# Last FFN of an eight-block network: experts' slots packed into 23 tiles of 128 rows, with the capacity search moved inside the tiles

## The chip, the cores and the metric

The kernel runs on one core of a Trainium2 chip. A core has five engines, each with its own instruction stream: TensorE (PE in the profile, its weight loads PEld), VectorE (DVE), ScalarE (ACT), GpSimd (POOL) and SyncE (SP, which here only issues DMAs). They wait for one another by semaphores. Sixteen DMA engines move data between HBM and the on-chip memory SBUF; TensorE writes to PSUM, which has eight banks. The metric is device time in microseconds.

## The reference

The network keeps a residual `x` of 8 x 128 tokens (T = 1,024) with 128 features, and runs four times an attention (or mixing) step and an FFN. The last FFN, the one that is changed, is a mixture of eight experts with two choices per token and a capacity of 320 tokens per expert:

```python
def _L3_ffn_ref(hidden_states, router_gate, gate_w, up_w, down_w):
    x = hidden_states.reshape(-1, H)                       # T=1024, H=128, I=512, E=8, K=2
    cap = int(CAPACITY_FACTOR * ((T * K + E - 1) // E))    # 320
    probs = jax.nn.softmax(x @ router_gate, axis=-1)
    topw, topi = jax.lax.top_k(probs, K)
    topw = topw / (topw.sum(-1, keepdims=True) + 1e-09)
    gates = jnp.zeros((T, E), x.dtype).at[jnp.arange(T)[:, None], topi].set(topw)
    top_g, tok_idx = jax.lax.top_k(gates.T, cap)           # each expert keeps its 320 largest gates
    xe = x[tok_idx]
    h = jax.nn.silu(jnp.einsum('ech,ehi->eci', xe, gate_w)) * jnp.einsum('ech,ehi->eci', xe, up_w)
    ye = jnp.einsum('eci,eih->ech', h, down_w) * top_g[..., None]
    out = jnp.zeros_like(x).at[tok_idx.reshape(-1)].add(ye.reshape(-1, H))
    return out.reshape(B, S, H)
...
x = x + jnp.tanh(g_ffn[3]) * _L3_ffn_ref(_layernorm(x, axis=-1), ...)
```

The second FFN is a mixture too: eight experts, one choice per token, no capacity, one up-projection with gelu.

## The kernel before

All matrices are float32. Each engine's program is one long hand-ordered list, attention streams and FFNs in the order of the network.

**The second FFN (F1 in the code)** works on packed tiles. Each token's expert and its rank among that expert's tokens give a row number; each expert's rows begin at a multiple of 128, so 15 tiles (`TILES1`) always suffice. VectorE makes a map from rows to tokens (`token_map`); POOL gathers each tile's 128 rows from a table in HBM by an indirect DMA (L628), six tiles ahead; SP reads the tile's expert from `expert_of` into a register (L467) and loads its 512 KB of weights (L468) into one of four buffers; TensorE transposes the rows (L1093), multiplies up (L1101) and down (L1109); ScalarE copies the transposed rows (L1435) and applies the gelu (L1441); VectorE copies the output out of PSUM (L2031); POOL sends it by an indirect DMA to each token's place in HBM (L633). TensorE starts the next tile's up before this tile's down. At the end SP loads the sums back (L473).

**The last FFN (F3)** is built otherwise. After the router (`route_f3`, gates ready at L1784) VectorE and TensorE search for each expert's threshold: gates are positive floats, so their bits order like integers, and 10 rounds of 3 bits each set eight trial thresholds (L1889), compare all gates with them (L1893), count with eight matmuls (L1066), and keep the largest trial that 320 gates reach (L1897, L1900). Ties at the threshold get a second count and a rank. From the kept tokens come slots, three tiles (128, 128, 64 rows) per expert, and `token_map` with 24 columns. Then `slot_mixture` goes expert by expert: three gathers (L657), three transposes (L1153), eight up-matmuls (16 instructions) of 320 columns (L1162), ScalarE's silu (L1476), VectorE's product (L2025), down in three row tiles (L1172), two copies (L2014, L2015) and three sends (L665). The weights of an expert (768 KB) are loaded once, those of experts 0 and 1 ahead of the fourth attention layer (L434, L438). Tokens dropped by the capacity have no slot; their places in `token_sums` are cleared early (L451, 1 MB). At the end SP loads the two halves of both choices' sums (L503), and ScalarE and VectorE weight them with `w_end` (L1490, L2049) and add.

Of the kernel before, what the change touches and what calls it, by code (L numbers as in the profile page):

```python
# [58 lines left out]
SLOT_TILES = [(i * P, min(P, CAP - i * P)) for i in range(-(-CAP // P))]  # L59
# [84 lines left out]
COLUMNS3 = E3 * len(SLOT_TILES)  # L144
ROW_TILES = 6

# [7 lines left out]
def flamingo(nc, a, out):  # L154
    ctx = ExitStack()
    with ctx:
# [3 lines left out]
        def sem(name):  # L160
# [18 lines left out]
        slot_base = misc[:, 8:16]  # L179
        token_1 = misc[:, 32:40]  # L180
        spare_token = misc[:, 40:40 + TILES1]
        count_row = const[:, 8, :]
        tile_starts = misc[:, 56:64]
        tile_number = misc[:, 64:64 + TILES1]
        partition = misc[:, 80:81]
        spare_sum = misc[:, 96:96 + COLUMNS3]
# [91 lines left out]
        w_up = w_all[:, :, 0:2 * HALF].rearrange("p e (c n) -> p e c n", c=2)  # L278
        w_dn = w_all[:, :, 2 * HALF:].rearrange("p e (k d) -> p e k d", d=D)
# [20 lines left out]
        x_slot = sb("x_slot", [P, 2, len(SLOT_TILES), D])  # L300
        tile_x = [x_slot[:, n % 2, n // 2, :] for n in range(ROW_TILES)]

        x_slot_t = kv[:, :, :].rearrange("p b d -> p (b d)")[:, 0:2 * CAP].rearrange("p (e c) -> p e c", e=2)
        y_slot = x_in[:, 0:2 * len(SLOT_TILES), :].rearrange("p (e t) d -> p e t d", e=2)
        y_tile = [y_slot[:, n % 2, n // 2, :] for n in range(4)]
        slots_of_tokens = sq[:, :, :].rearrange("p b d -> p (b d)").bitcast(BF16).rearrange("p (i k) -> p i k", k=P)
        tiles_of_tokens = xn[:, :, :].rearrange("p b d -> p (b d)").bitcast(BF16)[:, 0:4 * NB * COLUMNS3].rearrange("p (i v c) -> p i v c", v=2, c=COLUMNS3)
        in_tile = xn[:, :, :].rearrange("p b d -> p (b d)").bitcast(BF16)[:, 4 * NB * COLUMNS3:6 * NB * COLUMNS3].rearrange("p (i c) -> p i c", c=COLUMNS3)
        row_bits = sb("row_bits", [P, 2, 2 * NB], I32)
        tile_cmp = sb("tile_cmp", [P, TILES1, 8])  # L310
        spent = tile_cmp[:, :, :].rearrange("p t e -> p (t e)")
        number, empty = spent[:, 0:COLUMNS3], spent[:, COLUMNS3:2 * COLUMNS3]
        row_parts = spent[:, 2 * COLUMNS3:2 * COLUMNS3 + 4 * NB].rearrange("p (v i) -> p v i", v=2)
        gather_of = sb("gather_of", [P, COLUMNS3], I32)
        send_of = sb("send_of", [P, COLUMNS3], I32)
        w_end = sb("w_end", [P, 2 * NB])
        hid_s = hid[:, :, :, 0:CAP]
# [4 lines left out]
        w_tile = [w_all[:, 0, HALF:], w_all[:, 1, HALF:], spare_w[:, 0, :], spare_w[:, 1, :]]  # L322
        hid_t = hid[:, 0, 0:2, :].rearrange("p e (k t) -> p e k t", t=P)
        tiles = sb("tiles", [P, 6, 8])
        tile_expert = sb("tile_expert", [P, TILES1])
        expert_of = sb("expert_of", [P, TILES1], I32)
# [3 lines left out]
        token_sums = nc.dram_tensor("token_sums", [2 * T + COLUMNS3 * P, D], F32, kind="Internal").ap()  # L330
# [21 lines left out]
        up_loaded, down_loaded = ([sem(f"{name}{p}") for p in range(2)] for name in ("up_loaded", "down_loaded"))  # L352
# [9 lines left out]
        trial_ready, cmp_ready, cnt_ready, take_ready, thr_ready = (  # L362
            sem("trial_ready"), sem("cmp_ready"), sem("cnt_ready"), sem("take_ready"), sem("thr_ready"))
# [3 lines left out]
        slots_loaded, slot_ps, slot_t = [sem("slots_loaded0"), sem("slots_loaded1")], sem("slot_ps"), sem("slot_t")  # L367
# [16 lines left out]
        def _(sp):  # L384
# [46 lines left out]
            def weights_up(names, e, p, tiles):  # L431

                for c, name in enumerate(names[0:2]):
                    sp.dma_start(w_up[:, p, c, 0:tiles * P],  # L434
                                 a[name][bass.ds(e, 1), :, :].rearrange("o k n -> (o k) n")).then_inc(up_loaded[p], 16)
# [12 lines left out]
            while run % pieces:  # L448
                pieces += 1
# [61 lines left out]
        def _(pool):  # L511
# [158 lines left out]
            for e in range(3):  # L670
                slots(e)
# [1558 lines left out]
```

## Time and profile before

| | us |
|---|---|
| median of 3 runs | 685.32 (684.0 to 685.85) |
| the profiled execution | 686.89 |
| its span, first to last instruction | 685.1 |
| TensorE busy | 524.5 (77%) |
| VectorE busy | 357.3 (52%) |
| ScalarE busy | 252.2 (37%) |
| GpSimd busy | 164.9 (24%) |
| mean granted TensorE clock | 0.882 |

The profile is one execution. Times in its views count from the start of the span. The granted clock is that of TensorE as a share of its upper level of 2.4 GHz; 0.50 is the lower level of 1.2 GHz. A matmul's end is modelled from the pipeline, so that distances between starts tell more than single durations; a float32 matmul shows as two instructions.

### The profile page before, as it was taken

The numbers are of one execution on the slowest core, as the hardware profiler recorded it, in microseconds if no ns is written. First come the engines' busy times: TensorE is split into PE (matmuls) and PEld (weight loads), VectorE is DVE, ScalarE is ACT, GpSimd is POOL, SyncE is SP. The second block draws the span as 40 slices with busy tenths as digits, with TensorE's granted clock in tenths as the row PEclk, the third lists the DMA queues.
The fourth block names the chain that finished last, engine by engine and source line by source line (L and its number), as shares of the span: only waits on it lengthen the run. The fifth ranks groups of instructions, "written<-read, shape, count | busy, mean of one in ns | idle before, by whom it ended". The sixth has DMA issues, their size and how long they took to land.

```text
span 685.1 us, 12032 instructions
## 1 busy us (share of the span) xinstructions
PE 524.5 (77%) x4193; PEld 359.6 (52%) x4193; DVE 357.3 (52%) x1038; ACT 252.2 (37%) x508; POOL 164.9 (24%) x204
## 2 busy tenths in 40 slices
PE   3898999899899899799953883899947132199990
PEld 2565666666565556566543872566522021167770
DVE  4655676666545568766554113565543655523322
ACT  2255665454444532365621231455525000032221
POOL 3104162444211100020003652000000100257631
PEclk9999999999999999999975897899967555589995
DMA  8243213122223000223224774222100110024413
GB/s 233 64 124 63 68 43 76 35 62 48 49 49 104 2 1 0 63 63 75 51 61 129 209 228 134 62 56 62 41 1 0 30 33 0 13 75 136 143 54 101
DMA packets 69612, 48.70 MB, mean 71 GB/s; under 512 B 8370, under 2 KB 63412, under 8 KB 69556
## 3 DMA queue, kind: packets, MB, share of 16 engines
q1 hardware_dynamic: 65300, 42.18, 23.4%
q0 software_dynamic: 2496, 4.59, 2.6%
q10 hardware_dynamic: 1760, 1.19, 0.6%
q8 instruction: 33, 0.54, 0.3%
q14 instruction: 23, 0.19, 0.1%
HBM read 23.63 MB, written 5.44 MB: 42 GB/s over the span
## 4 chain that ended last, share of the span: by engine, by line
PE 60%; DVE 14%; issue 7%; DMA 7%; ACT 6%; POOL 4%; SPq 1%; DVEq 0%; ACTq 0%; POOLq 0%
PE bank L830 6%; PE bank L847 6%; PE bank L1162 6%; PE bank L849 5%; PE bank L859 5%; PE bank L815 4%; PE bank L783 3%; PE bank L1172 3%; PE bank L871 3%; PE bank L784 3%; ACT q_st L1309 2%; PE bank L1001 2%; PE bank L1101 1%; DMA hid<-in_w 1%; DMA w_all<-in_w 1%
## 5 line engine op out<-in xcount | busy, mean ns | idle before, releaser
L1323 ACT ACTIVATE probs<-bank 128x512 f32<-128x512 f32 x160 | 95.5, 597 | 104.5 <-PE bank L849 103.2
L1596 DVE TENSOR_REDUCE neg_max<-bank 128x4 f32<-128x512 f32 x160 | 107.2, 686 | 23.2 <-PE bank L830 21.5
L830 PE MATMUL bank<-k_blk,q_st 128*128 128x512 f32 x160 | 85.4, 539 | 6.8 <-issue 3.6
L847 PE MATMUL bank<-q_blk,k_st 128*128 128x512 f32 x160 | 81.1, 507 | 0.7 <-DVE max_t L1602 0.6
L849 PE MATMUL bank<-max_t,selm 128*128 128x128 bf16 x640 | 65.1, 226 | 0.0
L859 PE MATMUL bank<-probs,v_pad 128*32 128x128 f32 x1280 | 59.4, 282 | 4.3 <-ACT probs L1323 4.2
L849 PEld LDWEIGHTS bank<-max_t,selm 128*128 128x128 bf16 x640 | 37.2, 100 | 38.3 <-issue 37.3
L783 PE MATMUL bank<-qk_hi,sel 128*128 128x256 f32 x144 | 43.1, 322 | 12.6 <-POOL qk_lo L548 4.9
L859 PEld LDWEIGHTS bank<-probs,v_pad 128*32 128x32 f32 x1280 | 27.6, 108 | 28.6 <-ACT probs L1323 14.6
L562 POOL COPY v_pad<-v_st 128x128 f32<-128x128 f32 x32 | 11.4, 357 | 126.5 <-PE bank L859 115.2
L1162 PE MATMUL bank<-kv,w_all 128*128 128x320 f32 x128 | 40.8, 465 | 0.8 <-ACT kv L1467 0.6
L784 PE MATMUL bank<-qk_lo,sel 128*128 128x256 f32 x144 | 39.5, 297 | 0.0
L783 PEld LDWEIGHTS bank<-qk_hi,sel 128*128 128x128 f32 x144 | 29.7, 206 | 17.8 <-issue 15.6
L830 PEld LDWEIGHTS bank<-k_blk,q_st 128*128 128x128 f32 x160 | 32.1, 202 | 13.0 <-issue 5.0
L1602 DVE TENSOR_TENSOR max_t<-bank,max_t 16x128 bf16<-16x128 f32 x40 | 11.2, 280 | 52.3 <-ACT max_t L1329 51.9
L657 POOL DMA_INDIRECT x_slot<-table,gather_of x24 | 22.7, 946 | 57.9 <-DVE gather_of L1867 49.4
L847 PEld LDWEIGHTS bank<-q_blk,k_st 128*128 128x128 f32 x160 | 31.9, 199 | 7.9 <-issue 4.2
L2025 DVE TENSOR_TENSOR hid<-bank,probs 128x320 f32<-128x320 f32 x32 | 15.7, 491 | 38.7 <-ACT probs L1476 38.7
L1162 PEld LDWEIGHTS bank<-kv,w_all 128*128 128x128 f32 x128 | 23.8, 199 | 13.7 <-issue 3.8
L536 POOL TENSOR_TENSOR rstd<-ve,neg_half 128x2 f32<-128x2 f32 x12 | 8.4, 701 | 92.5 <-DVE ve L1517 92.5
L784 PEld LDWEIGHTS bank<-qk_lo,sel 128*128 128x128 f32 x144 | 29.8, 207 | 0.9
L1001 PE MATMUL bank<-x_t,w_all 128*128 128x512 f32 x64 | 30.0, 594 | 0.0
(326 smaller groups left out, 1015.1 us busy)
## 6 DMA issues: line engine op xcount, KB each, us to landing
q_blk<-q_st SPq DMA_DIRECT2D x160, 64.0 KB, 2.1
k_blk<-k_st SPq DMA_DIRECT2D x128, 64.0 KB, 2.0
w_all<-in_w SPq DMA_DIRECT2D x8, 512.0 KB, 4.6
hid<-in_w SPq DMA_DIRECT2D x7, 512.0 KB, 5.1
w_all<-in_g SPq DMA_DIRECT2D x8, 256.0 KB, 2.7
w_all<-in_u SPq DMA_DIRECT2D x8, 256.0 KB, 2.9
w_all<-in_d SPq DMA_DIRECT2D x8, 256.0 KB, 3.0
table<-x_row SPq DMA_DIRECT2D x6, 256.0 KB, 2.6
```

What stands on the lines that cost most here:

```text
L657: pool.indirect_dma_start(x_slot[0:n, p, t, :], None, table3, bass.IndirectOffsetOnAxis(ap=gather_of[0:n, col:col + 1], axis=0)).then_inc( ...
L783: pe.matmul(cut, sel[:, 2 * which * NG + g, :], pair(qk_hi[:, which, :, :]), start=True, stop=False)
L784: m = pe.matmul(cut, sel[:, (2 * which + 1) * NG + g, :], pair(qk_lo[:, which, :, :]), start=False, stop=True)
L815: pe.matmul(dst[:, :].rearrange("p (g k) -> p g k", g=NG), ident_b[:, :], mask_of(q, transposed), start=True, stop=False, skip_group_check ...
L830: pe.matmul(dst[:, :], q_st[:, q.e, g, :], k_blk[:, q.e, g, :], start=not mask, stop=True, skip_group_check=True).then_inc(s_ready, 1)
L847: pe.matmul(dst[:, :], k_st[:, q.u.k % 2, q.e, g, :], q_blk[:, q.e, g, :], start=not mask, stop=False, skip_group_check=True)
L849: m = pe.matmul(dst[:, j * P:(j + 1) * P], selm[:, QUAD * g + j, :], max_t[:, q.e, :], start=False, stop=True, skip_group_check=True)
L859: m = pe.matmul(PV[32 * j:32 * j + 32, g * P:(g + 1) * P], v_pad[:, q.e, QUAD * g + j, :], probs[:, g, j * P:(j + 1) * P], start=True, sto ...
L1001: m = pe.matmul(bank[2 * c + p][:, :], w0[:, e, c, :], x_t[:, th * HALF:(th + 1) * HALF], start=True, stop=True)
L1162: m = pe.matmul(bank[2 * c + k % 2][:, 0:CAP], w_up[:, p, c, f], x_slot_t[:, p, :], start=True, stop=True)
L1323: act.activation(probs[:, g, :], SHIFT[g % 2][:, :], ACT.Exp, scale=q.u.layer.scale).then_inc(exp_done, 1)
L1596: dve.tensor_reduce(neg_max[:, q.e, QUAD * g:QUAD * (g + 1)], SCORE[g % 2][:, :].rearrange("p (h k) -> p h k", h=QUAD), AX_X, ALU.max, neg ...
```

## The change

Both choices of every token get a row, whether or not the capacity keeps it, so that the map needs no threshold: 2,048 rows, packed per expert into 23 tiles of 128 (`TILES3`). The last FFN then runs like the second: tile by tile, the expert from a register, but with gate and up weights, silu and product, and with 768 KB of weights per tile in two DMAs (512 KB and 256 KB) into one of six buffers. SP loads tiles 0 and 1 at once when the experts are known, tiles 2 to 5 when the gather of two tiles earlier has landed, and each further tile when the tile six before it is done. The search's rounds are laid into tiles 1 to 11: VectorE's half behind the output copy, TensorE's count between the next tile's transpose and the last tile's down. A token that the capacity drops gets weight 0 in `w_end`, so its row is computed and then not used. The clearing DMA and the early loads of two experts' weights are gone. The routing operations of the second FFN move into `tile_slots`, shared by both. Cut to its core:

```diff
# SP
-            sp.dma_start(flat, acc[:, :, :]...broadcast_to([P, pieces, run // pieces])).then_inc(cleared, 16)
...
-            for p in range(2):
-                weights_up(w_f3, p, p, F3.tiles)
-                weights_down(w_f3, p, p, F3.tiles)
             attention(THIRD)
...
-            with sp.Fori(1, E3 // 2) as i:
-                expert(i, 0)
-                expert(i, 1)
+            sp.wait_ge(experts_ready, 2)
+            for j in range(TILES3):
+                if j >= 6:
+                    sp.wait_ge(tile_y, TILES1 + j - 5)
+                if 2 <= j < 6:
+                    sp.wait_ge(tile_loaded[j - 2], 16 * turn(F3, j - 2, ROW_TILES))
+                e = sp.value_load(expert_of[0:1, j:j + 1], min_val=0, max_val=E3 - 1)
+                for dst, cut in ((w3_up, slice(0, 2 * HALF)), (w3_down, slice(2 * HALF, 3 * HALF))):
+                    sp.dma_start(dst[j % 6], a["w3"][bass.ds(e, 1), :, cut].rearrange("o k n -> (o k) n")).then_inc(w3_loaded[j % 6], 16)
# POOL: the gathers and sends of the second FFN, now for both
+            def tile_traffic(blk, tiles, nth):
+                pool.wait_ge(gather_ready, nth)
+                for j in range(ROW_TILES):
+                    gather(blk, j)
+                pool.wait_ge(send_ready, nth)
+                for j in range(tiles):
+                    if j + ROW_TILES < tiles:
+                        gather(blk, j + ROW_TILES)
+                    send(blk, j)
# TensorE
+            def search(j):
+                if 2 <= j < 2 + ROUNDS:
+                    count_trials(j - 2)
+                if j == ROUNDS + 2:
+                    count_flags(bank[7], 3).then_inc(tie_ps, 1)
+                if j == ROUNDS + 3:
+                    ranks(4)
+            def gated_mixture():
+                def up(j):
+                    n, p = j % 6, j % 2
+                    pe.wait_ge(w3_loaded[n], 32 * (j // 6 + 1))
+                    pe.wait_ge(tile_t, TILES1 + j + 1)
+                    wait(pe, product_ready, j - 1)
+                    for c in range(2):
+                        for k in range(n_k):
+                            at = c * HALF + k * P
+                            m = pe.matmul(bank[2 * c + p][:, k * P:(k + 1) * P], w3_up[n][:, at:at + P], x_slot_t[:, p, 0:P], start=True, stop=True)
+                        m.then_inc(up_ps if c else gate_ps, 1)
+                def down(j):
+                    pe.wait_ge(product_ready, j + 1)
+                    pe.wait_ge(tile_done, TILES1 + j - 1)
+                    for k in range(n_k):
+                        m = pe.matmul(bank[4 + p][:, 0:D], hid_t[:, p, k, :], w3_down[n][:, at:at + D], start=k == 0, stop=k == n_k - 1)
+                    m.then_inc(tile_y, 1)
+                rows_of(F3, 0)
+                for j in range(TILES3):
+                    up(j)
+                    if j + 1 < TILES3:
+                        rows_of(F3, j + 1)
+                    search(j)
+                    if j > 0:
+                        down(j - 1)
+                down(TILES3 - 1)
-            capacity_counts()
-            token_map(2 * NB, COLUMNS3)
-            slot_mixture()
+            tile_counts(2)
+            token_map(2 * NB, TILES3)
+            gated_mixture()
# ScalarE
+            tile_rows_t(F3, 0)
+            for j in range(TILES3):
+                act.wait_ge(gate_ps, j + 1)
+                wait(act, product_ready, j - 1)
+                act.activation(silu[:, j % 2, :], bank[j % 2][:, :], ACT.Silu).then_inc(gated, 1)
+                if j + 1 < TILES3:
+                    tile_rows_t(F3, j + 1)
# VectorE
-                dve.memset(thr[:, :], 0).then_inc(thr_ready, 1)
-                with dve.Fori(0, ROUNDS) as i:
...
-                token_map(2 * NB, COLUMNS3, spare_sum)
+                link(dve.memset(thr[:, :], 0))
+                tile_slots(F3, both)
+                token_map(2 * NB, TILES3, spare_sum)
+            def search(j):
+                if 2 <= j < 2 + ROUNDS:
+                    finish_round(j - 2)
+                if 1 <= j < 1 + ROUNDS:
+                    start_round(j - 1)
...
+            def gated_mixture():
+                for j in range(TILES3):
+                    p = j % 2
+                    dve.wait_ge(gated, j + 1)
+                    dve.wait_ge(up_ps, TILES1 + j + 1)
+                    dve.wait_ge(tile_y, TILES1 + j - 1)
+                    dve.tensor_tensor(hid_t[:, p, :, :], bank[2 + p]..., silu[:, p, :]..., ALU.mult).then_inc(product_ready, 1)
+                    if j > 0:
+                        tile_out(F3, j - 1)
+                    search(j)
+                tile_out(F3, TILES3 - 1)
```

In `start_round` are the trials and the comparison (L1889 and L1893 of before), in `finish_round` the threshold's two operations (L1897 and L1900). Tiles 12 to 14 hold the ties and `w_end`. The host stores gate, up and down weights of an expert side by side in `w3`.

## Rows read from the trace of the kernel before

**Rows 1.** Chain of waits in the last FFN's routing: start us, us, what.
```profile
557.91 0.22 DVE rt L1784
...
582.00 0.28 DVE thr L1900
...
587.36 0.18 DVE row_bits L1850
...
592.54 0.19 DVE gather_of L1867
...
598.63 1.00 PE bank L1153 x3
```

**Rows 2.** Engine table of the last FFN's products: window, us, busy (instructions) per engine, clock, DMA.
```profile
604.80:668.60 63.80, 62.50 (x334) 45.76 (x332) 19.53 (x45) 16.61 (x38) 34.36 (x36) 0.99 0.36 106
```

**Rows 3.** Timeline at the end of the last FFN's products.
```profile
665.57 3.04 PE L1172 MATMUL bank<-w_all,hid 128*128 128x128 f32 x24 [1.10 <-issue]
...
674.30 0.38 SPq L503 DMA_DIRECT2D acc<-token_sums  x1
```

**Rows 4.** Timeline of the second FFN, from routing to its second tile.
```profile
360.51 0.20 DVE L1818 CAST flags_b<-rt 128x64 bf16<-128x64 f32 x1
...
364.12 0.17 DVE L1850 TENSOR_SCALAR row_bits<-row_of 128x8 int32<-128x8 int32 x1
...
367.38 0.17 DVE L1867 CAST gather_of<-tile_cmp 128x15 int32<-128x15 f32 x1
...
371.39 0.45 PE L1093 MATMUL bank<-const,x_slot 128*128 128x128 f32 x1 [2.56 <-DMA x_slot<-table,gather_of]
...
375.29 2.05 PE L1101 MATMUL bank<-kv,w_all 128*128 128x128 f32 x8 [0.73 <-ACT kv L1435]
```

**Rows 5.** Timeline of the second FFN, later tiles and the end.
```profile
383.93 1.16 PE L1101 MATMUL bank<-kv,w_all 128*128 128x128 f32 x8
...
403.72 1.16 PE L1101 MATMUL bank<-kv,hid 128*128 128x128 f32 x8 [1.02 <-DMA hid<-in_w]
...
405.78 1.13 PE L1101 MATMUL bank<-kv,w_all 128*128 128x128 f32 x8
...
406.85 1.06 PE L1109 MATMUL bank<-hid 128*128 128x128 f32 x8
...
407.83 1.16 PE L1101 MATMUL bank<-kv,w_all 128*128 128x128 f32 x8
...
412.40 1.11 PE L1109 MATMUL bank<-hid 128*128 128x128 f32 x8
...
416.89 1.93 SPq L473 DMA_DIRECT2D acc<-tile_sums  x4
```

**Rows 6.** Timeline of one of the ten search rounds.
```profile
566.72 0.61 PE L1066 MATMUL bank<-trials_b,ones_b 128*128 128x64 bf16 x8 [1.79 <-DVE trials_b L1893]
567.36 0.22 DVE L1897 SCALAR_TENSOR_TENSOR reached<-bank,trial 128x64 f32<-128x64 f32 x1 [0.70 <-PE bank L1066]
567.62 0.27 DVE L1900 TENSOR_REDUCE thr<-reached 128x8 f32<-128x64 f32 x1
...
568.36 0.69 DVE L1893 TENSOR_TENSOR trials_b<-rt,trial 128x512 bf16<-128x512 f32 x1
```

**Rows 7.** Engine table of four stretches; busy columns PE, PEld, DVE, ACT, POOL.
```profile
371.00:379.00 8.00, 6.42 (x27) 5.81 (x28) 0.00 (x0) 3.09 (x6) 4.72 (x5) 0.50 0.62 181
...
383.90:403.70 19.80, 15.12 (x119) 13.79 (x119) 2.27 (x8) 5.36 (x14) 13.85 (x15) 1.00 0.87 240
...
558.00:570.00 12.00, 3.04 (x40) 2.26 (x40) 6.97 (x21) 0.00 (x0) 0.00 (x0) 0.50 0.00 0
...
598.60:604.80 6.20, 5.55 (x12) 3.38 (x13) 0.49 (x1) 2.16 (x3) 4.65 (x5) 0.50 0.19 48
```

**Rows 8.** DMA queues from 364 to 412 us: packets, MB, share of 16 engines.
```profile
q1 hardware_dynamic: 2160, 7.87, 53.0%
q0 software_dynamic: 864, 1.77, 15.1%
```

More of the change, by code:

```diff
@@ L58 @@
 TILES1 = (T + E1 * (P - 1)) // P
-SLOT_TILES = [(i * P, min(P, CAP - i * P)) for i in range(-(-CAP // P))]
+TILES3 = (2 * T + E3 * (P - 1)) // P
 GATE_BITS, DIGIT = 30, 3
@@ L299, in flamingo @@
         row_f = sb("row_f", [P, NB])
[L300 to L305, printed above, removed]
+        x_slot = sb("x_slot", [P, ROW_TILES, D])
+        tile_x = [x_slot[:, n, :] for n in range(ROW_TILES)]
@@ L1910, in route_f3 @@
-                link(dve.tensor_tensor(equal, gate, limit, ALU.is_equal))
-                dve.wait_ge(tie_ps, 3)
-                link(dve.tensor_tensor(fits, logits, quota[:, :].unsqueeze(1).broadcast_to([P, NB, 8]), ALU.is_lt))
-                link(dve.tensor_tensor(equal, equal, fits, ALU.mult))
-                link(dve.tensor_tensor(chosen, chosen, equal, ALU.add))
-                weights = wts[:, :, :]
-                link(dve.tensor_tensor(weights, gate, chosen, ALU.mult))
-                dve.tensor_scalar(flags_b[:, :, :], weights, 0.0, None, ALU.is_gt).then_inc(tie_flags, 1)
@@ new lines, in search @@
+                if j == ROUNDS + 3:
+                    dve.wait_ge(tie_ps, 4)
+                    link(dve.tensor_tensor(fits, logits, quota[:, :].unsqueeze(1).broadcast_to([P, NB, 8]), ALU.is_lt))
+                    link(dve.tensor_tensor(equal, equal, fits, ALU.mult))
+                    link(dve.tensor_tensor(chosen, chosen, equal, ALU.add))
+                if j == ROUNDS + 4:
+                    both = rt[:, 3:5, :].rearrange("p c (b e) -> p c b e", e=8)
+                    held = rt[:, 5:7, :].rearrange("p c (b e) -> p c b e", e=8)
+                    weights, total = wts[:, :, :], rt[:, 8, 0:2 * NB]
+                    link(dve.tensor_tensor(weights, gate, chosen, ALU.mult))
+                    link(dve.tensor_tensor(held, both, weights.unsqueeze(1).broadcast_to([P, 2, NB, 8]), ALU.mult))
+                    link(dve.tensor_reduce(total.rearrange("p (c b) -> p c b", c=2), held, AX_X, ALU.add))
+                    dve.tensor_scalar(w_end[:, :], total, tgs[:, 7:8], None, ALU.mult).then_inc(end_ready, 1)
```

390 lines of the change are left out of this document (123 added, 267 removed).

## The prediction

> **What bounds the kernel now.** I read the chain of waits first, from the point where the last FFN's gates are known. The gates are finished at 558.13 us (557.91 + 0.22). The next 24 us are the capacity search: its last reduction ends at 582.28. Then the kept tokens get their slots (to 587.36), the map from slots to tokens is made (587.36 to 592.73), three gathers land, and TensorE transposes the first rows at 598.63 [rows 1]. So 40.5 us pass between gate and first row, and TensorE does no product in them. The engine table for the products that follow shows the other kind of limit: TensorE is busy 62.50 of 63.80 us at granted clock 0.99 [rows 2], with experts of 320 rows each, so whatever is added to its matmuls there lengthens the stage. The products end at 668.61 (665.57 + 3.04) and the sums are loaded back from 674.30 on [rows 3]. Products take 598.63 to 668.61, 70.0 us; the way back 5.7 us; the last 10.8 us to 685.1 (two loads, weighting, output) stay as they are.
>
> The change is easy to price because the second FFN already has this form: 15 packed tiles of 128 rows, weights chosen by a register. Its rows are the nearest ones for nearly everything added.
>
> **From gates to the first tile.** The 10 rounds and the tie handling leave this stretch. What stands in their place is `tile_slots`, then the same `token_map`. In the second FFN `tile_slots` took from 360.51 to 364.12, 3.6 us, with 64 flags and 15 tiles [rows 4]. Here five of its operations handle twice the flags or 23 tiles; at 0.06 us more each I take 3.9. Add 0.25 for clearing the threshold first. The map has 16 columns of tokens as before and 23 tiles where there were 24, so 5.4 us [rows 1]. In the second FFN the row indices were ready at 367.55 and the first tile was transposed at 371.39, 3.85 us later, with two weight loads in flight as there will be here [rows 4]; only one gather has to land, not three. Sum: 0.25 + 3.9 + 5.4 + 3.85 = 13.4 us against 40.5: **27.1 us saved**. Bounds: 26.5 if the index work grows with the elements, 28 if it does not grow at all.
>
> **The products, TensorE's side.** A tile needs eight matmuls up (gate and up, 128 columns each), one transpose, four down. In the second FFN, where nothing was waited for, four up and a transpose took 405.78 to 406.85, 1.07 us, and four down 406.85 to 407.83, 0.98 us [rows 5]. A tile here is 1.07 + 2 x 0.98 = 3.03 us, and 23 of them 69.7. That is close to the 70.0 of before although 23 x 128 = 2,944 rows are computed, not 8 x 320 = 2,560.
>
> The search's counts come on top. One round's eight small matmuls took 0.61 us [rows 6] at granted clock 0.50 [rows 7]; half of it at the upper level, 0.31, ten times is 3.1; the tie counts 0.4. The start costs too. Before, the first 6.2 us of the products ran at granted clock 0.50, and in the second FFN the first 8 us did [rows 7], where four matmuls took 2.05 us [rows 4] and not 0.98. I take 6.2 us at half speed, 3.1 lost. TensorE also stands empty while the first two tiles' transposes pass through ScalarE: from 371.39 to 375.29 only 2.05 of 3.9 us were the first tile's matmuls [rows 4], so 1.85 less the 0.15 that the sum has already, 1.7. 69.7 + 3.1 + 0.4 + 3.1 + 1.7 = **78.0 us if TensorE sets the pace**; 75 if the clock rises at once.
>
> **What must stay beside it.** The rounds' VectorE work is priced at nothing because TensorE's matmuls cover it. A round is two operations of 0.22, a reduction of 0.27 and the trials' comparison of 0.69, 1.4 us [rows 6], some 1.5 with the links between them. VectorE can start it about 0.4 us into a tile, after copying the last tile's output out, and TensorE asks for the trials after its eight up-matmuls and the transpose, 2 x 0.98 + 0.1 = 2.06 us into the tile. 0.4 + 1.5 = 1.9, so it just fits. Behind the waiting counts stand the down-matmuls of the tile before; if the cover failed wholly, 10 tiles would each pay about 1.5 us. VectorE's whole tile is 0.69 for the product (the trials' 128x512 as nearest row), 2.27 / 8 = 0.28 for the copy [rows 7] and 1.5: 2.5 of 3.3. ScalarE had 5.36 us in eight of the second FFN's tiles, 0.67 each, and POOL 13.85 us for 15 indirect DMAs, 0.92 each [rows 7]; POOL issues two per tile, 1.85 plus gaps, and 46 in all where it had 48. The weights of the gates (`w_end`) are ready at tile 14 of 23 and wait for nothing.
>
> **The products, the DMA side.** This is the disputed cost. Weights were read once per expert, 8 x 768 KB = 6.3 MB; now once per tile, 18.1 MB, and each tile also gathers and sends 64 KB: 917 KB per tile. Over the second FFN's stage the queue of weights moved 7.87 MB in 53.0% of the 16 engines' 48 us and the indirect queue 1.77 MB in 15.1% [rows 8], that is 309 GB/s and 244 GB/s if they were busy always. A tile would then take the engines 2.54 + 0.54 = 3.1 us. TensorE wants one per 3.03 (3.3 with a round). So the two run nearly level. Tiles 0 and 1 are loaded during the map; 21 remain: 21 x 3.1 = 65 us at full share, 71 at a share of 0.92, 75 at the 0.87 that the second FFN reached between 383.90 and 403.70 [rows 7], then about 2 us to land and 3.9 us for the last tile's matmuls. That gives 71, 77 and 81 us for the stage. Six buffers, not four, let SP keep more loads in flight than there, which speaks for the higher shares; near-equal rates always cost something, so I take **80 us** for the stage, 10.0 more than before, with 75 and 92 as bounds (92 is a share of 0.75).
>
> The Trainium skill (DMA: Bandwidth & Descriptors, section Bandwidth) puts the limit for a core's reads from HBM at about 358 GB/s. An estimate from it is 2.56 us per tile; then TensorE alone would set the stage at 78.0 and the kernel would come out 2 us faster than I say. The rows above stay nearer 300 GB/s, and I go by them.
>
> **End and the rest.** Before, the last expert's three sends follow one another behind the last product, 5.7 us to the first load of sums [rows 3]. In the second FFN the last down-matmuls ended at 413.51 and the load was issued at 416.89, 3.4 us [rows 5]: one send. **2.3 us saved**. SP loses seven issues elsewhere (six early weight loads before the fourth attention layer, the 1 MB clear); at the 0.38 us of a like issue [rows 3] that is at most 2.7 us, but SP is not in the chain in either place, so I take 0. SP's own loop now issues two loads per tile, 0.76 us by the same row, and reads one register, beside 3 us of matmuls.
>
> **Sum.** 685.1 - 27.1 + 10.0 - 2.3 = 665.7 us of span, 19.4 less. The profiled execution took 686.89 us for its 685.1 of span and lies 1.6 above the median of 685.32; taken from the median, the forecast is **666 us**.
>
> **The rivals.**
> - *The weights set the pace.* In the second FFN eight tiles passed from 383.93 to 403.72 [rows 5], 2.47 us for each 512 KB, TensorE waiting for the load before most of them. If only that pace holds, a tile of 768 KB takes 3.7 us: 21 x 3.7 + 2 + 3.9 = 83.8 us of stage, 669.8 us in all; at a share of 0.75, 678. For it: the engines were already 0.87 busy there [rows 7]. Against: two more buffers, and loads need not wait for the tile just finished. Chance 0.30.
> - *The search is not covered.* The margin of about 0.15 us per tile turns out negative and the counts wait a full round: 10 x 1.5 = 15 us, 681 us. A partial miss of 0.3 us per tile costs only 3. Chance of the full form 0.05.
> - *Slower: the clock falls back.* If waiting for weights brought TensorE to the lower level, a tile would be 3 x 2.05 + 0.4 = 6.5 us [rows 4], and a whole stage of such tiles 150 us: 735 us. It decides from six tiles on: 6 x 3.5 = 21 us eats the gain of 19.4. Against it, between 383.90 and 403.70 the granted clock stayed 1.00 although TensorE was busy only 15.12 of 19.80 us [rows 7]; here it would idle less. Chance 0.04. By the Trainium skill (TensorE: Matmul & The Clock Gate, section on HAM oscillation) a kernel with few rows per weight tile went back to the low clock at every wait for its weights; the trace of the second FFN does not bear that out.
> - *The gain is larger.* The stage is TensorE's 75 to 78 us and the removed DMAs give a little: 660 to 663. Chance 0.15.
>
> **How the numbers follow.** The forecast case (stage 78 to 82 us, 664 to 668 us) has chance 0.46. The range runs from 658 (stage 75, all bounds good, the removed issues paying) to 678 (share 0.75), which leaves out the uncovered search, the clock and worse. A measurement of this kernel tells differences over about 0.3%, 2 us. No change would need a stage of 99 us, a share of 0.70 or less: 0.02 of the weights' chance goes to same for that, the clock's 0.04 is slower, and all else ends faster, 0.94.
>
> **What would show it.** The first transpose of the last FFN near 571.5 us (right within 1). The products from there 78 to 82 us, TensorE busy almost throughout at clock 1.00 after some 6 us; waits for the weights below 3 us in total if TensorE sets the pace, over 6 if the rival holds, with DMA shares of 0.9. No wait of the counts for the trials above 0.1 us. The last down-matmul to the load of sums 3.4 us. The forecast is wrong if the first row comes late, if the tiles run at more than 3.6 us in the second half of the stage, or if the clock leaves its upper level.

## The result, and the profile after

The changed kernel took **659.34 us** (median of 4 runs, 657.06 to 661.38); the kernel before took 685.59 us beside it (4 runs, 684.0 to 686.98). The ratio is 0.9578 with an interval of 0.9532 to 0.9624, so the change saves 4.2%, between 3.8 and 4.7. Times the median of before that is 656.4 us (653.2 to 659.6). The forecast was 666: faster, as said, but by 26 to 29 us (26.2 by the medians, 28.9 by the ratio) and not 19, and 656.4 lies just under the low end of 658, though its interval reaches into the range. One stage holds nearly the whole difference. (Where a kernel below has an execution more than 1.5% slower than its fastest, once each in a5 and b1, the median counts it and the ratio leaves it out.)

The profiled execution after took 661.38 us, the slowest of its four, with a span of 659.6. Its gates are finished at 560.02, 1.9 us later than before. That is scatter ahead of the change: the fourth attention layer took 86.83 us in this execution and 84.07 before, and in another execution of the same changed kernel it took 84.16 (table of stages, below).

**From gate to first row.** VectorE's timeline:

```profile
559.80 0.23 DVE L1706 TENSOR_TENSOR rt<-rt 128x64 f32<-128x64 f32 x1
...
564.10 0.17 DVE L1780 TENSOR_SCALAR row_bits<-row_of 128x16 int32<-128x16 int32 x1
...
569.23 0.18 DVE L1797 CAST gather_of<-rope_t 128x23 int32<-128x23 f32 x1
```

And TensorE's, where the products begin:

```profile
572.87 0.48 PE L1046 MATMUL bank<-const,x_slot 128*128 128x128 f32 x1 [4.11 <-DMA x_slot<-table,gather_of]
573.80 3.44 PE L1090 MATMUL bank<-kv,w_all 128*128 128x128 f32 x16 [0.46 <-ACT kv L1373]
```

These answer to [rows 1] and [rows 4]. The threshold's clearing and the slots take 4.25 us (560.02 to 564.27), the map 5.14 (to 569.41), the gather and its landing 3.46: 12.84 us where the kernel before needed 40.5.

**The products.** They run from 572.87 to 645.50, 72.6 us where the forecast had 80. The engine table by stretch answers to [rows 2] and [rows 7] (busy time and count of PE, PEld, DVE, ACT, POOL, then clock, DMA share, GB/s):

```profile
566.00:574.00 8.00, 1.65 (x18) 1.13 (x19) 3.02 (x7) 0.60 (x2) 2.95 (x3) 0.50 0.51 176
574.00:582.00 8.00, 7.54 (x54) 7.34 (x55) 2.41 (x5) 2.94 (x6) 4.27 (x5) 0.83 0.85 264
...
590.00:598.00 8.00, 8.00 (x82) 7.57 (x81) 5.46 (x16) 1.85 (x5) 4.39 (x6) 1.00 1.03 384
...
606.00:614.00 8.00, 8.00 (x82) 7.57 (x81) 5.27 (x16) 1.75 (x4) 4.40 (x6) 1.00 0.91 296
...
622.00:630.00 8.00, 8.00 (x74) 8.00 (x73) 3.89 (x11) 2.62 (x6) 5.55 (x7) 1.00 1.00 313
```

The clock rises 4 us into the stage and stays at 1.00. Beside matmuls that never pause, the weight loads (PEld) fill 7.57 of 8 us while the search runs and 8.00 of 8 once it is over: from then on TensorE has no idle moment. From 582 to 630 us the DMA engines are 0.90 to 1.03 busy, and yet TensorE does not wait for weights. Waits of TensorE's weight loads from 572 to 646 us (total, times, longest), all of them:

```profile
PEld bank L1046 <- DMA x_slot<-table,gather_of: 4.2, 1, 4.2
PEld bank L1018 <- DVE trials_b L1827: 1.9, 9, 0.2
PEld bank L1090 <- issue: 1.4, 2, 0.7
```

The first stands ahead of the first row. Nothing names the weights. SP's queue shows the other side:

```profile
SPq L468 <- PE bank L1099: 20.0, 14, 1.7
```

Fourteen times SP waits for TensorE to leave a buffer before it can issue the next load: all six then hold weights or are being loaded. Together the two views say that the loads wait for the matmuls and not the reverse; SP's waits alone would not, since in the second FFN of the kernel before SP waited for TensorE too (11 times, 21.2 us in all, from 364 to 412 us) while TensorE waited for loads. The queues from 555 to 640 us answer to [rows 8]:

```profile
q1 hardware_dynamic: 6624, 18.09, 63.6%
q0 software_dynamic: 1344, 2.76, 11.7%
```

A tile after the search, in the timeline from 618 to 626 us:

```profile
619.23 1.95 PE L1090 MATMUL bank<-kv,hid 128*128 128x128 f32 x16
...
621.02 0.27 PE L1046 MATMUL bank<-const,x_slot 128*128 128x128 f32 x1
...
621.13 1.06 PE L1099 MATMUL bank<-w_all,hid 128*128 128x128 f32 x8
...
622.02 1.95 PE L1090 MATMUL bank<-kv,hid 128*128 128x128 f32 x16
```

From start to start: up 1.79, transpose 0.11, down 0.89, a tile **2.79 us** where the forecast said 3.03. A tile with a round, from 600 to 607 us:

```profile
600.06 1.95 PE L1090 MATMUL bank<-kv,hid 128*128 128x128 f32 x16
600.33 0.29 DVE L1934 COPY x_in<-bank 128x128 f32<-128x128 f32 x1 [0.79 <-PE bank L1099]
600.53 0.21 DVE L1833 SCALAR_TENSOR_TENSOR reached<-bank,trial 128x64 f32<-128x64 f32 x1
...
601.35 0.69 DVE L1827 TENSOR_TENSOR trials_b<-rt,trial 128x512 bf16<-128x512 f32 x1
...
601.84 0.27 PE L1046 MATMUL bank<-const,x_slot 128*128 128x128 f32 x1
602.09 0.29 PEld L1018 LDWEIGHTS bank<-trials_b,ones_b 128*128 128x128 bf16 x8 [0.22 <-DVE trials_b L1827]
...
603.31 1.95 PE L1090 MATMUL bank<-kv,hid 128*128 128x128 f32 x16
```

3.25 us, 0.46 more. The counts wait 0.2 us for the trials: VectorE copies the last output first, then does the round, and finishes 1.98 us into the tile (602.04 - 600.06), while TensorE asks after 1.9.

**The end** answers to [rows 3] and the last rows of [rows 5]:

```profile
644.34 1.16 PE L1099 MATMUL bank<-kv,hid 128*128 128x128 f32 x8
...
646.34 0.97 POOL L607 DMA_INDIRECT token_sums<-x_in,send_of  x1 [0.30 <-issue]
648.69 0.39 SPq L476 DMA_DIRECT2D acc<-token_sums  x1
```

From 645.50 to 648.69 it is 3.19 us, where the forecast had 3.4 and the kernel before 5.7.

### The profile page after: what moved, and what is told of

It is laid out like the page before. It is cut to its first block and busy times, and to the rows that moved or that the text cites. A ratio compares the mean times of both kernels' runs of the same rounds, so it can differ in the third digit from the quotient of the medians.

```text
span 659.6 us, 12624 instructions
## 1 busy us (share of the span) xinstructions
PE 524.0 (79%) x4432; PEld 375.7 (57%) x4432; DVE 359.6 (55%) x1041; ACT 254.8 (39%) x514; POOL 164.5 (25%) x202
## 5 line engine op out<-in xcount | busy, mean ns | idle before, releaser
L601 POOL DMA_INDIRECT x_slot<-table,gather_of x38 | 36.8, 969 | 54.1 <-issue 30.0
L1934 DVE COPY x_in<-bank 128x128 f32<-128x128 f32 x38 | 11.1, 292 | 52.8 <-PE bank L1066 40.3
L607 POOL DMA_INDIRECT token_sums<-x_in,send_of x23 | 23.1, 1004 | 25.1 <-DVE x_in L1934 24.8
L1954 DVE TENSOR_TENSOR hid<-bank,probs 128x512 f32<-128x512 f32 x23 | 15.9, 692 | 24.0 <-PE bank L1090 23.4
```

What stands on the lines that cost most here:

```text
L601: pool.indirect_dma_start(tile_x[n], None, table, bass.IndirectOffsetOnAxis(ap=gather_of[:, j:j + 1], axis=0)).then_inc(tile_loaded[n], 16)
L607: pool.indirect_dma_start(sums, bass.IndirectOffsetOnAxis(ap=send_of[:, j:j + 1], axis=0), y_tile[j % 4], None).then_inc(sums_sent[j % 4], 16)
```

## The experiments

Most runs change one thing in the changed kernel; a6, b2, b3 and b4 put two or more changes together. Each was run beside the kernel before, whose medians on the three chips were 689.87 (first four runs), 687.63 (second four) and 688.21 (last four); totals are compared by their ratio to it. A difference of 1 us drowns in whole runs: eleven executions of the kernel before spread over 8 to 10 us on each chip, more than the 2 us that the prediction thought it could tell, and in the profiled executions the stretch up to the second FFN's first row alone took between 365 and 374 us; so stages are compared as well, worked out from the marks of each run's trace (first transpose, last down-matmul, last gate, load of sums):

| us | second FFN | fourth attention layer | gate to first row | products | end |
|---|---|---|---|---|---|
| before | 42.12 | 84.07 | 40.49 | 69.98 | 5.69 |
| after | 42.38 | 86.83 | 12.84 | 72.63 | 3.19 |
| a1_same | 41.84 | 84.16 | 12.81 | 72.69 | 3.19 |
| a2_four_buffers | 41.70 | 84.20 | 12.81 | 74.86 | 3.16 |
| a3_w3_once | 44.19 | 86.43 | 12.71 | 73.66 | 3.19 |
| a4_no_search | 41.86 | 86.58 | 12.75 | 68.66 | 3.53 |
| a5_f1_once | 35.64 | 86.83 | 12.78 | 72.69 | 3.19 |
| a6_f1_copy_first | 34.03 | 86.41 | 12.80 | 73.57 | 3.18 |
| a7_warm | 43.47 | 86.47 | 12.65 | 72.18 | 3.19 |
| a8_search_in_front | 41.78 | 86.33 | 34.90 | 68.53 | 3.19 |
| b1_search_first | 43.76 | 86.71 | 12.69 | 71.35 | 3.19 |
| b2_warm_early_loads | 42.08 | 86.81 | 15.71 | 72.90 | 3.19 |
| b3_best | 38.67 | 86.47 | 15.93 | 71.21 | 3.20 |
| b4_orders | 42.23 | 86.81 | 12.68 | 71.36 | 3.19 |

My theory after the result: the tile of the second FFN from which the price of 3.03 came was not free of waits; ScalarE paced it. Against it stood that the second FFN's tile was slowed by its loads, that the weights still cost something in the last FFN, and that the clock at the start explains the difference.

### a1_same: the changed kernel once more

> The changed kernel once more, unchanged, for a tighter ratio and a second profile. In the first profile the fourth attention layer began 2.75 us slower than before the change, with TensorE's granted clock longer at 0.50. If that is a matter of the single run, this profile shows that stretch within 0.5 us of before, a span of 655 to 658 us and a ratio near 0.958. If the change itself causes it (the early weight loads ahead of that layer are gone), the 2.75 us are here again and the span is 659 to 660 us. The last FFN's products should again take 72.6 us in both cases.

Measured 660.07 us (656.61 to 663.27), ratio 0.9575 (0.9523 to 0.9627). The fourth attention layer was back at 84.16 us. It takes 84 or 86.5 in all these runs, and the edits don't decide which.

### a2_four_buffers: less room for the weights

```diff
-                if j >= 6:
-                    sp.wait_ge(tile_y, TILES1 + j - 5)
+                if j >= 4:
+                    sp.wait_ge(tile_y, TILES1 + j - 3)
...
-                    sp.dma_start(dst[j % 6], ...).then_inc(w3_loaded[j % 6], 16)
+                    sp.dma_start(dst[j % 4], ...).then_inc(w3_loaded[j % 4], 16)
```

> The last FFN's weights in four buffers, not six; the output is the reference's. Theory (TensorE sets the pace, the buffers only hide landing times): a load of 768 KB lands in 5 to 6 us and now has about 3 tiles of 2.8 to 3.3 us to do so, so tiles are late by little: products 73 to 78 us, total 0 to 5 us above the changed kernel. Rival (it is the deep window that lets the DMA engines run near their full share): the products fall to the second FFN's pace of 3.7 us per tile, 84 us, total 11 us or more above the changed kernel.

Measured 664.48 us, ratio 0.9621 (0.9556 to 0.9686); products 74.86 us, 2.2 more, within the theory's 73 to 78. Tiles with a round kept their 3.25; of tiles 16 to 21, which need 2.79 us each, five took 2.98 to 3.80, and the waits name the weights:

```profile
PEld bank L1090 <- DMA w_all<-in_w: 1.5, 3, 0.9
```

So the two rates are nearly level, as the prediction had said; the six buffers are what keeps that from costing time.

### a3_w3_once: no weights after tile 5

```diff
-            for j in range(TILES3):
-                if j >= 6:
-                    sp.wait_ge(tile_y, TILES1 + j - 5)
+            for j in range(6):
...
-                    pe.wait_ge(w3_loaded[n], 32 * (j // 6 + 1))
+                    pe.wait_ge(w3_loaded[n], 32)
```

> Only the first six tiles' weights are loaded; tiles 6 to 22 multiply with what lies in the buffers, so 13 MB of transfers are left out and the last FFN's values are other ones. Theory (no tile waits for weights): products 72.6 us as before, total within 1 us of the changed kernel. Rival of the prediction (near-equal rates cost something): total 2 us or more below the changed kernel, by shorter waits or by quicker matmuls, sends and gathers.

Measured 661.78 us, ratio 0.9614 (0.9547 to 0.9681); products 73.66 us. Its DMA engines were 0.21 busy, not 0.93, and every tile kept its pace, 3.25 with a round and 2.79 without:

```profile
580.00:634.00 54.00, 54.00 (x532) 52.05 (x531) 32.45 (x86) 14.99 (x35) 32.47 (x35) 1.00 0.21 58
```

The same stretch of the changed kernel, from 584 us on:

```profile
584.00:638.00 54.00, 54.00 (x532) 52.09 (x532) 31.95 (x85) 15.46 (x35) 32.53 (x34) 1.00 0.93 304
```

532 matmuls in 54 us either way. The 13 MB of weights that a3 leaves out cost the stage nothing in the changed kernel; the 2 us that I added for near-equal rates are refuted. (That a3's stage is 1 us longer comes from its first two tiles, 4.48 and 3.36 us, since its clock rose later. Its total, by the ratio 2.7 us above a1's, missed the expected 1 us; its second FFN and its fourth attention layer, which the edit does not touch, took 2.4 and 2.3 us longer than a1's, and the intervals of the two ratios overlap.)

### a4_no_search: the capacity left out

```diff
                     if j + 1 < TILES3:
                         rows_of(F3, j + 1)
-                    search(j)
                     if j > 0:
                         down(j - 1)
```

VectorE's rounds and ties go with it.

> The capacity search is left out of the tiles (no token is dropped), all else is the changed kernel. The changed kernel's trace has 3.26 us for a tile with a round and 2.79 without, and 0.3 more for each of two tiles with tie counts: theory 72.6 - 5.1 = 67.5 us of products, total 5.1 us below the changed kernel. By the prediction's term (0.31 per round and 0.4 for the ties) it would be 3.5 us; if the search's VectorE work also delayed something outside the tiles, more than 6.

Measured 656.6 us, ratio 0.9533 (0.9471 to 0.9595). Every tile from the third on takes 2.79 us; the products 68.66. Its first two tiles took 4.48 and 3.45 us where the changed kernel's took 4.22 and 2.59, 1.1 us more, so the search costs 4.0 + 1.1 = 5.1 us. Here tiles want their weights fastest, and the DMA engines are busy all the time (share 1.01):

```profile
586.00:594.00 8.00, 8.00 (x74) 8.00 (x74) 2.96 (x6) 2.63 (x6) 5.61 (x6) 1.00 1.01 389
594.00:602.00 8.00, 8.00 (x75) 8.00 (x74) 2.74 (x6) 2.62 (x6) 5.86 (x6) 1.00 1.01 338
```

Still no wait names the weights. A tile of 917 KB in 2.79 us is 329 GB/s; at the same share of 1.01 the engines moved 389 GB/s in one stretch and 338 in the next. So a busy share near 1 does not stand for one rate, and 3.1 us per tile, which I had worked out from bytes per busy share, was not a limit.

### a5_f1_once and a6_f1_copy_first: the tile that the price came from

The second FFN's weights are loaded for its first four tiles only (a5); a6 has the same edit, and in addition ScalarE copies the next tile's rows ahead of the gelu:

```diff
             for j in range(TILES1):
-                tile_hidden(j)
                 if j + 1 < TILES1:
                     tile_rows_t(F1, j + 1)
+                tile_hidden(j)
```

> In the second FFN only the first four tiles' weights are loaded, tiles 4 to 14 use what lies in the buffers (its values are other ones); all else is the changed kernel. It asks what set the 2.05 us of the second FFN's tiles from which the prediction took its price per matmul. Theory (ScalarE: the copy of the next tile's transposed rows stands behind the gelu, and TensorE's next up-matmuls wait for it): with no load to wait for, every tile from the fifth on takes 2.0 to 2.1 us. Rival (the loads landed just in time): the tiles fall to the 1.89 us that 16 matmul instructions and a transpose take at 0.111 per weight load. Total 5 to 6 us below the changed kernel by the theory, 7 to 8 by the rival.

> As the run with the second FFN's weights loaded only four times, and in addition ScalarE copies the next tile's transposed rows ahead of the gelu. Theory (ScalarE's order set the 2.05 us): 1.89 us per tile. Rival (something else makes a matmul 0.2425 us there, contention or the transposes): still 2.05 us per tile.

Measured: a5 651.36 us, ratio 0.9452 (0.9386 to 0.9518); a6 652.29, 0.95 (0.9443 to 0.9558). In a5, with no load to wait for, tiles 3 to 13 take 2.03 us each from start to start, within 0.02 of the 1.07 + 0.98 that I had read. One of them, in a5's timeline:

```profile
380.66 0.27 PE L1045 MATMUL bank<-const,x_slot 128*128 128x128 f32 x1
...
380.86 0.60 ACT L1378 ACTIVATE hid<-bank 128x512 f32<-128x512 f32 x1 [1.26 <-PE bank L1057]
...
381.35 0.27 ACT L1372 ACTIVATE kv<-bank 128x128 f32<-128x128 f32 x1
381.69 0.97 PEld L1057 LDWEIGHTS bank<-kv,w_all 128*128 128x128 f32 x8
```

The next tile's row copy stands behind the gelu, ends at 381.62, and only then can its up-matmuls start. In a6 the copy comes first, and tiles 2 to 9 take 1.90:

```profile
378.73 0.27 PE L1045 MATMUL bank<-const,x_slot 128*128 128x128 f32 x1
...
379.04 0.28 ACT L1372 ACTIVATE kv<-bank 128x128 f32<-128x128 f32 x1 [1.13 <-PE bank L1045]
379.21 0.59 ACT L1378 ACTIVATE hid<-bank 128x512 f32<-128x512 f32 x1
379.62 0.97 PEld L1057 LDWEIGHTS bank<-kv,w_all 128*128 128x128 f32 x8
```

Matmul busy time shows none of it; the weight loads do. The engine tables of these tiles, a5 first, then a6:

```profile
380.66:397.00 16.34, 16.34 (x139) 15.86 (x138) 2.33 (x8) 6.13 (x16) 12.38 (x13) 1.00 0.26 51
```

```profile
376.83:390.00 13.17, 13.17 (x121) 13.17 (x119) 2.04 (x7) 5.36 (x14) 10.06 (x11) 1.00 0.22 52
```

PE is full in both; PEld is full only in a6. With this the theory is shown: the price of 3.03 contained a wait for ScalarE. The totals could not have told: the second FFN became 6.7 us shorter in a5, between the two forecasts, and whole runs scatter by more than lies between them.

In a6 the pace of 1.90 does not last. Tiles 10 to 13 take 2.41, 1.96, 2.51 and 2.56 us, and the weight loads of their transposes wait for rows:

```profile
PEld bank L1045 <- DMA x_slot<-table,gather_of: 1.8, 3, 0.6
```

By then GpSimd issues one gather and one send per tile with 0.30 us between two:

```profile
394.10 0.97 POOL L600 DMA_INDIRECT x_slot<-table,gather_of  x1 [0.30 <-issue]
395.37 0.99 POOL L606 DMA_INDIRECT tile_sums<-x_in,send_of  x1 [0.30 <-issue]
```

That is 2.56 us per tile. The last FFN has the same two issues in each tile of 2.79 us, so a TensorE tile could become only some 0.2 us shorter there before GpSimd sets the pace (an estimate from these rows; no run tries it).

### a7_warm: the clock raised ahead of the products

```diff
             tile_counts(2)
+            keep_busy(12)
             token_map(2 * NB, TILES3)
+            keep_busy(12)
             gated_mixture()
```

`keep_busy(n)` issues n matmuls of 512 columns into a bank that nobody reads.

> The changed kernel with 12 idle matmuls of 512 columns ahead of the last token map and 12 behind it, into a bank that nobody reads, so that TensorE is busy while VectorE makes the map. Theory (the first tiles lose 2.4 us to the lower clock and the half-speed matmuls): the products begin at granted clock 1.00, take 70.2 to 70.8 us, and the total is 1.5 to 2.5 us below the changed kernel. Rival (the start waits for gathers and weights, not for TensorE): the tiles run faster but wait, total unchanged within 0.5 us, or later if an idle matmul stands ahead of the map's.

Measured 657.99 us (656.88 to 662.22), ratio 0.9578 (0.9534 to 0.9623). The clock reached its upper level at 567 us, ahead of the first row, and the first two tiles took 2.65 and 2.59 us. But the products, 72.18 us and not the expected 70.2 to 70.8, are only 0.5 us shorter. Tile 2 took 3.09 us, 0.3 more, as the next rows were late, and tile 3 took 4.08 where it is 3.15 in the changed kernel, for its weights were:

```profile
584.44 0.94 PE L1090 MATMUL bank<-kv,hid 128*128 128x128 f32 x6 [0.66 <-DMA hid<-in_w]
```

SP issues the loads of tiles 2 to 5 when the gather of two tiles earlier has landed, and that came no earlier than before. What the clock gave, late loads and rows took back, as the rival had it.

### a8_search_in_front: packed tiles, but the search as before

The ten rounds stand one after another ahead of the slots, TensorE's counts with them, and no longer in the tiles:

```diff
                 link(dve.memset(thr[:, :], 0))
+                for i in range(ROUNDS):
+                    start_round(i)
+                    finish_round(i)
                 tile_slots(F3, both)
```

> Half of the change: packed tiles, but the ten search rounds run one after another ahead of the row numbers, as they did before the change; the ties stay in the tiles. Theory: the rounds cost about 2.2 us each in front, 22 us, and the tiles get 4.5 us back: total 17 to 18 us above the changed kernel, some 9 to 10 below the kernel before. If packing by itself lost time, it would be at or above the kernel before.

Measured 679.51 us, ratio 0.9892 (0.9829 to 0.9955). That is 1.1% below the kernel before (0.5 to 1.7%), 7 us where 9 to 10 were expected. From gate to first row it is 34.90 us, 22.1 more, 2.2 per round; the products are 4.1 shorter. So moving the search inside the tiles is worth some 18 of the 27 us (by the ratios 0.0314 of 687.63, 21.6 us, with some 5 us of uncertainty), and packed tiles with a one-gather start and a one-send end the rest.

### b1_search_first and b4_orders: the round ahead of the output copy

```diff
+                    search(j)
                     if j > 0:
                         tile_out(F3, j - 1)
-                    search(j)
```

b4 has a6's order of ScalarE's operations in addition, with all weights loaded.

> The changed kernel with VectorE's half of a round ahead of the output copy instead of behind it; nothing is left out. In the changed kernel's trace TensorE's counts waited about 0.2 us for the trials in nine tiles. Theory (a round tile's 3.26 us are 2.79 + 0.24 for the count + 0.15 to 0.2 of this wait + 0.08): tiles with a round fall to 3.05 to 3.1 us, the products by 1.5 to 2 us. Rival (the 0.47 us are the count's own cost in TensorE): 3.26 us per tile as before.

> The two changes of order alone (rounds ahead of the output copy; rows' copy ahead of the gelu in the second FFN), no idle matmuls, nothing left out. Theory: products of the last FFN 1.5 to 2 us shorter; the second FFN's tiles mostly wait for loads, so it gains 0 to 1 us: total 1.5 to 3 us below the changed kernel.

Measured: b1 660.4 us, ratio 0.9552 (0.9483 to 0.9621); b4 660.34, 0.9571 (0.9511 to 0.9632). All tiles with a round now take 3.10 us, the wait for the trials is gone, and the products take 71.35. In b1 the counts follow the transpose at once:

```profile
600.83 0.27 PE L1046 MATMUL bank<-const,x_slot 128*128 128x128 f32 x1
...
600.94 0.40 PE L1018 MATMUL bank<-trials_b,ones_b 128*128 128x64 bf16 x8
```

3.10 - 2.79 = 0.31 us is the price of the counts in the prediction, to the hundredth. The products gained 1.3 us, a little less than the 1.5 to 2 expected; in whole runs this doesn't show, and b4's 1.5 to 3 us don't either. In b4 the second FFN's unhindered tiles take 1.90 us, yet its stage is 42.23: with the weights loaded, they are its limit, and what a tile gains is given back at the next wait.

### b2_warm_early_loads and b3_best: both starts mended, and everything at once

```diff
-                if 2 <= j < 6:
-                    sp.wait_ge(tile_loaded[j - 2], 16 * turn(F3, j - 2, ROW_TILES))
+                if 4 <= j < 6:
+                    sp.wait_ge(tile_loaded[j - 4], 16 * turn(F3, j - 4, ROW_TILES))
```

b2 has this and a7's idle matmuls. b3 adds both orders of b4 and idle matmuls ahead of the second FFN and of both routings.

> As the run with idle matmuls around the last token map, and in addition SP loads tiles 2 and 3 at once and tiles 4 and 5 when the first two gathers have landed. With idle matmuls alone the first two tiles ran at full clock but the next two then waited 2 us in all for their weights. Theory (clock and weights of tiles 2 to 5 together set the start): products 70 to 70.8 us. Rival (the DMA engines cannot bring these tiles sooner, loads and gathers only change places): first row later by 0.5 us or more, or the waits stay, and products plus start within 0.5 us of the changed kernel.

> All that the runs point to, nothing left out: rounds ahead of the output copy, ScalarE's copy of transposed rows ahead of the gelu in the second FFN, tiles 2 and 3 of the last FFN loaded at once, and idle matmuls in TensorE's gaps ahead of both routings and token maps. Theory: the last FFN's products 68.5 to 69.5 us, its transposes and router at full clock 2.5 us sooner, the second FFN 1 to 3 us shorter and its routing 2 to 3: total 6 to 10 us below the changed kernel. Rival (idle matmuls stand in the way or the clock falls in the gaps all the same): 2 to 4 us below, from the two orders alone.

Measured: b2 664.2 us, ratio 0.9624 (0.9548 to 0.9701); b3 659.31, 0.9577 (0.9519 to 0.9635). Both missed; b2 came out as its rival had it, with the first row later. With four tiles of weights in flight at the same time, b2's first gather, issued at 573.10, gave the first row only at 578.76; in the changed kernel it went from 570.19 to 572.87. The idle matmuls are not the cause: a7 has the same ones, and its first row came 12.65 us behind the gates, against 15.71 in b2. The row in b2:

```profile
578.76 0.48 PE L1046 MATMUL bank<-const,x_slot 128*128 128x128 f32 x1 [4.50 <-DMA x_slot<-table,gather_of]
```

Over these 4.5 us of waiting the clock fell back to 0.50 (it was 1.00 from 571 to 574), so the idle matmuls were in vain as well. b3 gains 3.7 us in the second FFN, whose first tiles ran at the upper clock (1.87 and 1.70 us, not 2.75 and 2.99), and 1.4 in the products, and loses 3.1 at the first gather; its clock, 1.00 ahead of the first row, fell to 0.50 between 1 and 2 us into the products, so its first two tiles still took 4.03 and 2.74 us. No version that computes the whole result is measurably faster than the changed kernel.

## Why the prediction was right or wrong, point by point

**Gate to first row: right.** 13.4 said, 12.84 measured: slots and clearing 4.25 (4.15 said), map 5.14 (5.4), gather 3.46 (3.85). The second FFN was a good model of it. a8 shows that the search was the cost: put back in front, it adds 22.1 us. The first transpose came at 572.87, outside the 571.5 within 1, only because the gates were 1.9 us later in this execution.

**The products: right in mechanism, wrong in size.** TensorE sets the pace, as said; the step that failed is *"A tile here is 1.07 + 2 x 0.98 = 3.03 us, and 23 of them 69.7"*, and with it *"near-equal rates always cost something, so I take 80 us"*. Term by term:

| | said | measured |
|---|---|---|
| 23 tiles | 69.7 | 64.2 (2.79 each) |
| ten rounds | 3.1 | 4.5 (3.1 of counts, 1.4 of waiting) |
| ties | 0.4 | 0.6 |
| low clock at the start | 3.1 | 1.6 |
| first transposes through ScalarE | 1.7 | 1.4 |
| weights | 2.0 | 0 (a3) |
| drain of the last matmuls | - | 0.4 |
| stage | 80.0 | 72.6 |

The start is worked out from the first two tiles, which have no down yet and would take 1.90 each: 4.22 + 2.59 - 3.80 = 3.0; a7, at the upper clock, has 2.65 + 2.59 - 3.80 = 1.4 of it. The terms add to 72.7.

*The price of a tile* came from [rows 5], from starts at 405.78 and 407.83 whose tile waited for no load. I called that unhindered. But a load was only the wait that I looked for; the other was ScalarE's, 2.03 - 1.90 = 0.13 us per tile (a5, a6). The matmul ends are modelled, so PE looks full there and the rows show no idle time in brackets. The trace of the kernel before had it all the same, in the tile that the price came from, as 1.92 us of weight loads (PEld) in 2.03:

```profile
406.63:408.66 2.03, 2.03 (x19) 1.92 (x18) 0.29 (x1) 0.77 (x2) 0.96 (x2) 1.00 0.62 155
```

and in its timeline, where the row copy behind the gelu ends at 407.71 and the next weight loads start at 407.83:

```profile
406.94 0.60 ACT L1441 ACTIVATE hid<-bank 128x512 f32<-128x512 f32 x1 [1.26 <-PE bank L1101]
407.44 0.27 ACT L1435 ACTIVATE kv<-bank 128x128 f32<-128x128 f32 x1
407.83 0.97 PEld L1101 LDWEIGHTS bank<-kv,w_all 128*128 128x128 f32 x8
```

Taking the 0.98 twice for the longer up doubled part of the error: without the wait, four matmuls are 0.89 us and a tile here 0.11 + 3 x 0.89 = 2.78. The last FFN doesn't have the wait, since its silu starts while the second half of the up-matmuls still runs (601.15 us in the tile from 600.06).

The Trainium skill says it as a rule (Perfetto Trace Analysis, section Identifying the Most-Contended Engine): matmul busy time is no good measure of how full TensorE is, the weight loads' busy share is one. The trace agrees: a5 and a6 both show PE full, and PEld 15.86 of 16.34 and 13.17 of 13.17.

*The weights.* The estimate of 3.1 us per tile took the second FFN's bytes per busy share as the engines' limit. In a4 the engines do a tile in 2.79, and move 338 or 389 GB/s at one and the same share. And the share of 0.93 did not hold TensorE up; it went with the pace at which TensorE left buffers. The near-equal rates cost something only with four buffers (a2: 2.2 us). That the DMA side's figure at full share, 71 us, lies near the measured 72.6 is chance: no tile waited for its weights.

The prediction set beside this an estimate by a limit of about 358 GB/s, which left the stage to TensorE alone. The Trainium skill says (Perfetto Trace Analysis, section Roofline) that a lone core can pull more than that share, up to some 435 GB/s. In a4 the engines moved 389 GB/s from 586 to 594 us and 338 from 594 to 602, gathers and sends included: more than that share in one stretch, and in neither the higher figure.

*"The round's VectorE work just fits": missed by a little.* 1.9 us needed and 2.06 allowed became 1.98 and 1.9, since the up-matmuls are faster than I had priced them. The partial miss of 0.15 us per tile costs 1.4 us; the rival in its full form (15 us) was far off.

**The end: right**, 3.19 for 3.4.

**The rivals.** The weights don't set the pace (a2, a3). The clock didn't fall back: 1.00 from 577 us to the last product. That speaks for this stage alone: the second FFN's waits for loads, on which the prediction leaned, were 1.4 us at most, and over b2's wait of 4.5 us the clock did fall. The larger gain, to which I gave 0.15, is what happened, and went below its 660 because the price of a tile was too high even for that case.

**Sum.** 27.65 saved at the gate, 2.65 lost in the products, 2.5 saved at the end: 27.5 us, which is a1's difference in span too (685.10 - 657.66 = 27.4). In the first profiled execution of the changed kernel it is 25.5 (685.1 - 659.6), since its gates came 1.9 us later.

## What to carry to other kernels

Take the price of a matmul group from weight loads that follow one another without a gap, not from the distance of two group starts: "nothing named in brackets" is not "nothing waited for", and another engine's order can hide in it. Two rates that are nearly level cost nothing here as long as the loads stayed ahead (six buffers), and 2.2 us when they did not (four); look at who waits for whom on both sides (SP waiting for TensorE means that the weights are ahead only where TensorE never waits for them). The serial rounds between two engines cost 2.2 us each when alone and 0.31 to 0.46 inside the full TensorE stream, so such a search belongs inside the work that doesn't depend on it.

## What the runs showed of the hardware that was not expected

- An indirect gather of 64 KB came through in 2.7 us (570.19 to 572.87) when two tiles' weights had nearly all landed (DMA share 0.39 from 568 to 572.8), and in 5.7 us (573.10 to 578.76) behind four tiles' weights (share 0.97 from 571 to 574 and 0.91 from 574 to 578.7). Loads issued early by SP's queue delayed the first small transfer of GpSimd's.
- The moment at which the clock rose moved by about 3 us between executions of like starts: 3.9 us after the first transpose in the changed kernel, 6.8 us in a4 (the first two tiles took 4.22 and 2.59 us in the one, 4.48 and 3.45 in the other). What decides it stays open.
- The fourth attention layer takes either 84.1 to 84.2 or 86.3 to 86.8 us, even in executions of one and the same kernel; this alone moves whole runs by 0.4%. The granted clock goes with it: in the three executions of 84 us (before, a1, a2) it rose to 1.00 some 12 us into the layer and stayed there, and in the eleven others it rose between 12 and 15 us, fell back to 0.50 between 15 and 19 us, and rose again by 22 us. TensorE stands still for 1 to 2 us there in both kinds, so what decides it stays open.
